# Six places in layer 1's ring of PSUM banks, shared with the transposes

### What is the reference?

```python
def _cin_layer(X0, Xi, W, b):
    H = W.shape[0]
    F0_, Fi = (X0.shape[1], Xi.shape[1])
    Wr = W.reshape(H, F0_, Fi)
    return jnp.einsum('hjk,bjd,bkd->bhd', Wr, X0, Xi) + b[None, :, None]
X0 = embedded_features
Xi = X0
res = []
for W, b in Ws:
    Xi = _cin_layer(X0, Xi, W, b)
    res.append(Xi.sum(axis=2))
return jnp.concatenate(res, axis=1)
...
h = jnp.concatenate([z, dense_ctx], axis=1)
h = jnp.maximum(h @ W_top1 + b_top1, 0.0)
h = jnp.maximum(h @ W_top2 + b_top2, 0.0)
y = h @ W_top3
```

### What was edited?

The ring has six places. Its users are listed in PE's order: the 160 banks of a block with the eight turns between them, 168 users, and user n takes place n % 6. A turn waits, as a bank does, until the user six before it has been read, and the bank six users after a turn waits until ACT has copied the turn out. In block 0 the first turns keep places of their own (`ps_t[r]` and `ps_t[4]`). In the last block, where four rows' turns and one fields' turn don't happen, their places stay empty and the next user waits for the one twelve before it. The top network's second layer uses the ring's places 4 and 5 in place of `ps_turn` and `ps_x1` for the first half, and `ps_x1` and place 0 for the second. No matmul, copy or DMA is added, taken away or moved in any engine's order.

```diff
-T_RING = 5
+T_RING = 6
...
+FIELD_TURN_AT = [CHUNK_SLOTS * c + X0_TURN_AT for c in range(CHUNKS)]
+RING_USERS = []
+for _p in range(SLOTS):
+    RING_USERS.append(("bank", _p))
+    if _p in FIELD_TURN_AT:
+        RING_USERS.append(("fields", FIELD_TURN_AT.index(_p) + 1))
+    if _p in TURN_AT:
+        RING_USERS.append(("rows", TURN_AT.index(_p)))
+assert len(RING_USERS) % T_RING == 0
+FIRST_FIELDS = 4
+
+
+def place_of(kind, x):
+
+    return RING_USERS.index((kind, x)) % T_RING
...
-        ps_turn = bank("ps_turn")
...
-        top2_banks = ((ps_turn, ps_x1), (ps_t[4], ps_t[0]))
+        top2_banks = ((ps_t[4], ps_t[5]), (ps_x1, ps_t[0]))
...
-            return ps_t[r] if once(k) and k == 0 else ps_turn
+            return ps_t[r] if once(k) and k == 0 else ps_t[place_of("rows", r)]
+
+        def fields_bank(k, c):
+
+            return ps_t[FIRST_FIELDS] if once(k) and k == 0 and c == 0 else ps_t[place_of("fields", c or CHUNKS)]
...
             def turn(k, r):
 
                 if r == 0:
-                    if not (once(k) and k == 0):
-                        pe.wait_ge(x0_t_set, CHUNKS * k)
                     pe.wait_ge(emb_in, 16 * F * (k + 1))
-                elif not (once(k) and k == 0):
-                    pe.wait_ge(x0_set, ETR * k + r)
+                if not (once(k) and k == 0):
+                    place_free(k - 1, "rows", r)
...
                 if u == X0_TURN_AT:
 
-                    if c == 0:
-                        pe.wait_ge(x0_set, ETR * (k + 1))
-                    else:
-                        pe.wait_ge(x0_t_set, chunk)
+                    if not (known and chunk == 0):
+                        place_free(k if c > 0 else k - 1, "fields", c or CHUNKS)
                     pe.wait_ge(copies_in[c % 2], 16 * COPIES * (2 * k + c // 2 + 1))
...
-            def bank_free(k, p):
-
-                so, qo = divmod(p - T_RING, BANKS)
-                go = TILES * k + so
-                if qo in ACT_BANKS:
-                    pe.wait_ge(act_scaled, len(ACT_BANKS) * go + ACT_BANKS.index(qo) + 1)
+            def read(k, kind, x):
+
+
+                if kind == "fields":
+                    pe.wait_ge(x0_t_set, CHUNKS * k + x + 1)
+                elif kind == "rows":
+                    pe.wait_ge(x0_set, ETR * (k + 1) + x + 1)
                 else:
-                    pe.wait_ge(dve_steps, DVE_UNITS * go + dve_units_before(qo + 1))
+                    so, qo = divmod(x, BANKS)
+                    go = TILES * k + so
+                    if qo in ACT_BANKS:
+                        pe.wait_ge(act_scaled, len(ACT_BANKS) * go + ACT_BANKS.index(qo) + 1)
+                    else:
+                        pe.wait_ge(dve_steps, DVE_UNITS * go + dve_units_before(qo + 1))
+
+            def place_free(k, kind, x):
+
+                n = RING_USERS.index((kind, x)) - T_RING
+                if n >= 0 and once(k) and k == BLOCKS - 1 and not has_user(n):
+                    n -= T_RING
+                if n >= 0:
+                    read(k, *RING_USERS[n])
+                elif not (once(k) and k == 0):
+                    read(k - 1, *RING_USERS[n])
+                elif RING_USERS.index((kind, x)) == FIRST_FIELDS:
+                    pe.wait_ge(x0_t_set, 1)
...
-                    if not (first and p < T_RING):
-                        bank_free(k, p)
+                    place_free(k, "bank", p)
                     w = FIELDS_OF[q] * H
-                    ps = ps_t[p % T_RING][:, 0:w]
+                    ps = ps_t[place_of("bank", p)][:, 0:w]
```

More of the change, by code:

```diff
@@ L507, in layer0 @@
                         x0_t[:, TPC * c:TPC * (c + 1), 0:F],
-                        ps_turn[:, :].rearrange("p (t j) -> p t j", t=TPC)[:, :, 0:F],
+                        fields_bank(k, c)[:, :].rearrange("p (t j) -> p t j", t=TPC)[:, :, 0:F],
                         ACT.Copy).then_inc(x0_t_set, 1)
@@ L574, in block_of @@
                             ins = act.activation(terms[:, s % 2, :, JB * n + x],
-                                                 ps_t[(BANKS * s + q) % T_RING][:, H * x:H * (x + 1)],
+                                                 ps_t[place_of("bank", p)][:, H * x:H * (x + 1)],
                                                  ACT.Copy, scale=x0_t[:, s, j:j + 1])
@@ L697, in block_of @@
                             to = terms[:, s % 2, :, ACT_UNITS + n % CHAINS] if n >= DVE_UNITS - CHAINS else mine
-                            t_j = ps_t[(BANKS * s + q) % T_RING][:, H * x:H * (x + 1)]
+                            t_j = ps_t[place_of("bank", p)][:, H * x:H * (x + 1)]
                             if n >= CHAINS or s > 0 or not first:
@@ L777, in layer0 @@
                 if u == X0_TURN_AT:
-                    if c == 0:
-                        pe.wait_ge(x0_set, ETR * (k + 1))
-                    else:
-                        pe.wait_ge(x0_t_set, chunk)
+                    if not (known and chunk == 0):
+                        place_free(k if c > 0 else k - 1, "fields", c or CHUNKS)
                     pe.wait_ge(copies_in[c % 2], 16 * COPIES * (2 * k + c // 2 + 1))
                     for t in range(TPC):
-                        ins = pe.transpose(ps_turn[:, P * t:P * t + PAIRS], x0_copies[:, c % 2, P * t:P * (t + 1)],
+                        ins = pe.transpose(fields_bank(k, c)[:, P * t:P * t + PAIRS], x0_copies[:, c % 2, P * t:P * (t + 1)],
                                            ident_sb[0:PAIRS, 0:PAIRS])
@@ L819, in layer2, with has_user, last_read @@
                     ins.then_inc(l2_done, 1)
-            def bank_free(k, p):
-                so, qo = divmod(p - T_RING, BANKS)
-                go = TILES * k + so
-                if qo in ACT_BANKS:
-                    pe.wait_ge(act_scaled, len(ACT_BANKS) * go + ACT_BANKS.index(qo) + 1)
-                else:
-                    pe.wait_ge(dve_steps, DVE_UNITS * go + dve_units_before(qo + 1))
+            def read(k, kind, x):
[3 more added lines that the diff above has]
+                    pe.wait_ge(x0_set, ETR * (k + 1) + x + 1)
+                else:
+                    so, qo = divmod(x, BANKS)
[14 more added lines that the diff above has]
+                    pe.wait_ge(x0_t_set, 1)
+            def has_user(n):
+                return RING_USERS[n][0] == "bank" or RING_USERS[n][0] == "fields" and RING_USERS[n][1] < CHUNKS
+            def last_read(place):
+                n = max(n for n in range(len(RING_USERS)) if n % T_RING == place and has_user(n))
+                read(BLOCKS - 1, *RING_USERS[n])
             def block_of(k, first, prepares):
@@ L910, in _ @@
             for m in range(TOP1 // P):
-                bank_free(BLOCKS - 1, SLOTS + m)
+                last_read(m)
                 top1(0, m)
@@ L918, in _ @@
             pe.wait_ge(top_lo, 6)
+            last_read(4)
+            last_read(5)
             for n in range(TOP1 // P):
@@ L923, in _ @@
                 top1(1, m)
-            bank_free(BLOCKS - 1, SLOTS + 4)
             for n in range(TOP1 // P - 1):
```

### What does the profiler show before the change?

How to read it: one execution, slowest core, us unless ns; L and a number is a source line. 1 busy time by engine, 2 the same in 40 slices (tenths; PEclk the granted TensorE clock), 3 DMA queues, 4 the chain that set the end, 5 groups by cost and what they waited for, 6 DMA issues and landing times. The chain is left out here.

```text
span 1355.4 us, 25867 instructions
## 1 busy us (share of the span) xinstructions
PE 1253.4 (92%) x5784; PEld 1009.7 (74%) x5784; DVE 1130.3 (83%) x2783; ACT 1070.6 (79%) x3052; POOL 880.2 (65%) x758
## 2 busy tenths in 40 slices
PE   0169999999999999999999999999999999999999
PEld 0047777887778877787778777787778877887777
DVE  2059989889987989889988889889988999989980
ACT  2138898788887898788987898878887899878971
POOL 7638858865787658865686748866686845434420
PEclk9959999999999999999999999999999999999999
DMA  6133213221321212221221213211222212211100
GB/s 224 19 89 82 63 47 76 62 52 33 79 70 41 62 46 72 58 51 39 70 73 42 58 39 78 62 47 47 56 73 52 58 36 82 61 45 46 35 16 1
DMA packets 76170, 79.43 MB, mean 59 GB/s; under 512 B 38667, under 2 KB 44939, under 8 KB 75478
## 3 DMA queue, kind: packets, MB, share of 16 engines
q1 hardware_dynamic: 66062, 75.68, 19.8%
q0 software_dynamic: 9984, 2.58, 2.5%
HBM read 11.72 MB, written 0.00 MB: 9 GB/s over the span
## 5 line engine op out<-in xcount | busy, mean ns | idle before, releaser
L574 ACT ACTIVATE terms<-ps_t,x_t 128x128 f32<-128x128 f32 x2560 | 870.1, 557 | 132.9 <-PE ps_t L843 69.6
L708 DVE SCALAR_TENSOR_TENSOR dve_sum<-ps_t,x_t,dve_sum 128x128 f32<-128x128 f32 x1920 | 547.9, 343 | 83.0 <-PE ps_t L843 77.6
L841 PE MATMUL ps_t<-w_hi,x_hi 128*128 128x512 f32 (+1 forms) x1280 | 527.6, 412 | 18.1 <-DVE terms L708 7.7
L843 PE MATMUL ps_t<-w_hi,x_lo 128*128 128x512 f32 (+1 forms) x1280 | 498.4, 389 | 0.0
L842 PE MATMUL ps_t<-w_lo,x_hi 128*128 128x512 f32 (+1 forms) x1280 | 498.2, 389 | 0.0
L287 POOL TENSOR_TENSOR z_lo<-z,z_hi 117x512 fp32r<-117x512 f32 x216 | 281.4, 1303 | 294.5 <-ACT z_hi L518 292.6
L683 DVE TENSOR_REDUCE x<-terms 128x64 f32<-128x1408 f32 x256 | 411.6, 1608 | 0.0
L404 POOL DMA_INDIRECT emb<-in_tbl,ids_cur x312 | 307.2, 985 | 76.2 <-issue 54.7
L841 PEld LDWEIGHTS ps_t<-w_hi,x_hi 128*128 128x128 f32 x1280 | 241.2, 188 | 89.1 <-DVE terms L708 20.8
L276 POOL TENSOR_TENSOR z<-x_shifted,x_copies 117x512 f32<-117x512 f32 x215 | 280.2, 1303 | 32.7 <-DMA x_shifted<-x 31.6
L843 PEld LDWEIGHTS ps_t<-w_hi,x_lo 128*128 128x128 f32 x1280 | 240.7, 188 | 51.3
(11 more groups left out here) (102 smaller groups left out, 560.3 us busy)
## 6 DMA issues: line engine op xcount, KB each, us to landing
x_shifted<-x SPq DMA_DIRECT2D x672, 78.0 KB
x_copies<-x SPq DMA_DIRECT2D x96, 78.0 KB
emb<-in_tbl,ids_cur POOLq DMA_INDIRECT x312
x_diag<-x_t SPq DMA_DIRECT2D x256, 9.8 KB
y_sb<-in_w SPq DMA_DIRECT2D x1, 2496.0 KB, 13.6
w_sb<-in_w SPq DMA_DIRECT2D x1, 2496.0 KB, 19.4
x<-x SPq DMA_DIRECT2D x8, 312.0 KB
x_diag<-in_mask SPq DMA_DIRECT2D x8, 160.0 KB, 3.0
```

Source lines behind the costliest of these rows:

```text
L574: ins = act.activation(terms[:, s % 2, :, JB * n + x], ps_t[(BANKS * s + q) % T_RING][:, H * x:H * (x + 1)], ACT.Copy, scale=x0_t[:, s, j: ...
L708: dve.scalar_tensor_tensor(to, t_j, x0_t[:, s, j:j + 1], b1_sb[:, :] if n == 0 else mine, ALU.mult, ALU.add).then_inc(dve_steps, 1)
L841: pe.matmul(ps, x1_hi[:, cols], w1_hi[:, js], start=True, stop=False)
L843: pe.matmul(ps, x1_lo[:, cols], w1_hi[:, js], start=False, stop=True).then_inc(bank_done, 1)
```

### How fast was the old version?

| what | value |
|---|---|
| time, median of 3 runs | 1356.95 us (1356.62 to 1358.53) |
| profiled execution's own time | 1357.53 us |
| its span in the profile | 1355.4 us |
| PE busy | 1253.4 us, 92% |
| DVE busy | 1130.3 us, 83% |
| ACT busy | 1070.6 us, 79% |
| POOL busy | 880.2 us, 65% |
| PE busy in 558 to 712 us | 151.1 of 154 us |
| DVE busy in 558 to 712 us | 138.4 of 154 us |
| ACT busy in 558 to 712 us | 131.0 of 154 us |

### What did the forecast say?

PE was taken to bound the kernel, so only its waits for bank space could go: 4 + 2 + 2.5, less about 1.5 that returns, is 7 us, giving 1350 us, with 1345 to 1356.5 as the range.

### What happened to the run time?

Run time went down by 0.79%.

| kernel | time, median | ratio to before, 95% interval |
|---|---|---|
| before | 1356.78 us (1356.26 to 1358.53) | |
| six places, first measurement | 1346.56 us (1345.44 to 1347.48) | 0.9921 [0.9909, 0.9933] |
| six places, second measurement | 1344.83 us (1344.25 to 1345.09) | 0.9909 [0.9892, 0.9925] |

The change took 10.2 us off, and 11.8 us in the second measurement, where the kernel before took 1356.65 us. The direction is right; the gain is larger than the 7 us predicted.

A forecast was written before the change was run, and what follows sets the result against it.

The forecast's parts named there:

- That PE is the bound and only its waits can be won: Inside the blocks PE is about 98% busy; only its waits for bank space, 21.8 us in all, can be won.
- That behind a turn the sixth place is used up by the turn, so those waits stay: Five banks behind each turn wait as before; short waits at slots 4, 84 and 124, about 3.6 us, stay.
- The wait at slot 6 for DVE's reading of slot 1: Slot 6 of each block, fields' turn between it and slot 1: the 5.0 us on DVE's sums stay.
- The term for the open ring: Banks not behind a turn, as slots 14 and 63: about 4 us of DVE terms' waits and 2 of ACT's go.
- The part that returns: Some of the won waits come back one bank later as ACT catches up; about 1.5 us off the sum.
- the wait of 0.93 us on ACT, put at slot 63: Open-ring wait of 0.93 us, placed at slot 63, said to go, with perhaps 0.2 coming back one bank later.
- The term for the rows' turns: Second rows' turn waits 0.94 us for ACT's copy of the first; some 0.4 of each goes, 2.5 us over seven.
- The strongest way to slower: Slots 7 and 92 each wait 0.5 us longer behind ACT's late turn copies: about 1361 us; slower by over 0.2%: 0.09.

### Why was the prediction right, and why the gain was larger?

**The main cause.** (A slot is one of a block's 160 banks, in order; a turn is a set of PE's transposes placed between two slots.) The kernel is 10.2 us faster (1356.78 to 1346.56 us, ratio 0.9921 [0.9909, 0.9933]; 11.8 us in a second measurement), and two thirds of it is the sixth place in the stretches of layer 1 in which no turn stands among the last six users. There PE may now run six banks ahead of DVE and ACT, not five. Making every bank wait again for the one five before it, with everything else of the change kept, took the time from 1344.83 to 1352.61 us, 7.8 us. The other third is that a rows' turn no longer waits for ACT's copy of the turn before it: with that wait alone put back the kernel took 1348.69 us, 3.9 us more. With both back it took 1356.4 us, which is the time before (1356.65).

**Where the five places ran out, and why.** Most of it, 5.0 us, lies at slots 10 to 14, with the restarts behind them, of the five blocks that follow a jump back in the loop. DVE comes late into them. In those five blocks alone the interval from slot 13 to 14 read 1.3 us; it read 0.7 in the other three, and in all eight with six places. Timeline of DVE, kernel after: the last two multiply-adds of one block, then the first of the next.

```profile
696.25 0.79 DVE L730 SCALAR_TENSOR_TENSOR terms<-ps_t,x_t,dve_sum 128x128 f32<-128x128 f32 x2
700.16 0.35 DVE L730 SCALAR_TENSOR_TENSOR dve_sum<-ps_t,x_t,b_sb 128x128 f32<-128x128 f32 x1 [3.12 <-PE ps_t L888]
```

Timeline of PE there: the last matmul of slot 1, for which the second of these rows waited by name.

```profile
694.71 0.40 PE L888 MATMUL ps_t<-w_hi,x_lo 128*128 128x512 f32 x1
```

It ended at 695.11, long before DVE was free at 697.04, so the 3.12 us are not a wait for PE. In the kernel before the same gap is 2.7 to 3.0 us; there, and at two of the five places in the kernel after, it is put down to an ACT copy for a later chunk. That copy isn't the cause either: at one return of the kernel after, DVE went on a microsecond before the copy began (timelines of DVE and of ACT, kernel after).

```profile
545.21 0.35 DVE L730 SCALAR_TENSOR_TENSOR dve_sum<-ps_t,x_t,b_sb 128x128 f32<-128x128 f32 x1 [2.75 <-PE ps_t L888]
...
546.23 0.39 ACT L528 ACTIVATE x_t<-ps_t 128x156 f32<-128x156 f32 x1
```

The gap stands at each of the five returns in the loop, in both kernels, and not where the code runs on without one (into blocks 1 and 7). So it goes with DVE's way back to the loop's head; no row shows what DVE does in it. With that lateness five places stalled PE at slots 6, 10 and 14; with six, of these only slot 6 is left. The rest of the two thirds: 0.19 us at slot 131 of five blocks and 0.1 for each restart, a stall of 1.1 us at slot 61 of one block, and 1.3 us in the last block, where DVE and ACT carry the top network's preparations too.

**That PE is the bound and only its waits can be won: right.** PE was busy 98% inside the blocks and no instruction changed; the blocks, first bank to last, shortened from 1215.4 to 1205.3 us, and what lies outside them moved by about half a us.

**That behind a turn the sixth place is used up by the turn, so those waits stay: right.** In the loop's blocks the waits at slots 4, 84 and 124, just behind a fields' turn, are 0.17 to 0.18 us in both kernels; in the last block those at 84 and 124 are 0.55 and 0.65 us, in both too. The wait at slot 6 for DVE's reading of slot 1 also stayed, 0.93 to 1.2 us before and 1.1 to 1.4 us after (timeline of PE, kernel after):

```profile
697.09 0.50 PE L886 MATMUL ps_t<-w_hi,x_hi 128*128 128x512 f32 x1 [0.18 <-DVE terms L730]
...
701.34 0.51 PE L886 MATMUL ps_t<-w_hi,x_hi 128*128 128x512 f32 x1 [1.34 <-DVE dve_sum L730]
```

It no longer totals 5.0 us only because PE itself came late in two of the five passes.

**The term for the open ring, 4 us of DVE's waits and 2 us of ACT's, less about 1.5 that returns: right mechanism, too small.** It made 4.5 us, and the run with that distance put back shows 7.8. What failed is that it took the idle time that the trace shows as the stall. Of the shown idle time even less went than forecast, 2.6 us of DVE's (the last block's 0.55 and 0.65 us, behind a fields' turn, were counted in and stayed) and 2.0 us of ACT's. But from start to start, in slots 9 to 158 without the rows' turns, the intervals that became shorter did so by 11.0 us. PE's rows overlap by 0.17 us, so the 0.46 us at slot 14 were 0.62; 0.17 to 0.19 us at slots 10 and 131 were not shown at all; and each stall's restart added 0.1. The part that returns was right: other intervals became 1.4 to 1.6 us longer, most of it in the last block (0.5 us at slot 132 alone) and 0.2 to 0.3 us behind the stall at slot 61. In slots 9 to 15 nothing returned: DVE was late by one gap and had spare time to catch up, so one more place was enough. One reading was also off: the wait of 0.93 us on ACT, put at slot 63, stands at slot 61 and in one block only; it was counted among ACT's total, so the sum did not suffer.

**The term for the rows' turns, 0.4 us in each of seven blocks, 2.5 us: nearly right, it is 3.9.** At slot 92 the interval fell from 2.19 to 1.73 us, 0.46 us a block and 3.3 us over seven, since the turn's own matmuls now run before the wait and the rest of the wait, 0.31 to 0.45 us, stands behind them. The remainder is 0.1 us a block at slot 100: the turn in front of it had waited for the one before it, a stall too short to be shown.

**The strongest way to slower, banks stalling behind ACT's late copies of turns:** only slot 92 waits on such a copy, 2.8 us over seven blocks, and that is less than the 6.5 us that the turns waited for ACT's copies before. Slot 7 has to wait for the copy of a fields' turn, and follows slot 6 by 0.7 to 0.8 us in both kernels.

**A cost that nobody expected took part of it back.** At two of the five returns to the loop's head PE stood 1.6 to 2.3 us longer (its interval from slot 159 to slot 0 read 2.15 to 2.84 us in place of 0.52) with more instruction fetching, which the profile before did not have. In the kernel after, a block entered so has no stall at slot 6, for DVE's lateness is then hidden, so only part of such a stall is lost. From slot 159 to slot 8, summed over the blocks, the six-place kernel took 3.7 us more than before in its first profile and 1.25 us more in its second; the run with both waits put back, which had two such stalls as well, took 0.4 us less. So the net cost is not fixed by these runs, and whether the change brought it is open. Part of the difference between the two profiles is TensorE's clock: behind one stalled return of the first, and behind none of the second, the granted clock was 0.50, the lower level of 1.2 GHz, from about 543 to 546 us. PE had stood idle for 2.2 us and then been busy for 1.7 us at full clock. From slot 0 to slot 4 it took 4.8 us there, against 3.3 in the second profile. The clock is the third figure from the end of these rows (busy times in two windows of the kernel after, the second behind its other stalled return):

```profile
543.00:544.00 1.00, 1.00 (x6) 0.91 (x5) 0.00 (x0) 1.00 (x4) 0.00 (x0) 0.50 0.34 75
...
1001.00:1003.00 2.00, 1.93 (x11) 1.62 (x12) 1.57 (x4) 0.93 (x4) 1.70 (x2) 1.00 0.32 72
```

**How much of the hit is luck.** The direction and the places of the gain follow from the forecast's mechanism. That 1346.6 us falls inside a range that began at 1345 owes something to two errors that work against each other: the waits were read too small, and the new stalls at the returns were not foreseen. By the intervals the ring and the rows' turns together won 13.4 to 13.7 us, and the entries of the blocks gave 1.25 to 3.7 us of it back.

### What carries over to other kernels?

Size a ring by the longest lateness of its readers, not by their mean load: DVE was idle one sixth of the time, and still one gap of 3 us at a loop's head used up five places of 0.7 us. A buffer kept for rare work can join the ring if the rare users take places in its order; then count which banks really gain a place, as the ones just behind such a user don't. When an engine's rows overlap, measure stalls from start to start.

### What did the runs show of the hardware?

- DVE lost 2.7 to 3.1 us at each return to the head of its loop, with work waiting for it at least in the last 2 us of each gap (profiles of the kernel before and after). The profile put the gap down to an ACT copy at six of these ten returns and to PE at four; at one of them DVE went on 5.0 us after that matmul of PE had ended, and at another 1.0 us before the ACT copy began.
- Instruction fetches depend on the pass. One queue's packets go with PE's stalls and are taken here to be PE's. In the profile before, that queue (19 packets) was silent from about 380 us to 1160 us, that is, for several whole passes of the loop, and PE went through its returns at 0.52 us, the interval that it has in straight code. In the first profile of the kernel after it was active again in two more stretches, from about 540 us and from about 1000 us, and each began with one of the two stalls of 2.0 to 2.3 us. Over six profiles the packets were 19, 28 or 37 for 0, 1 or 2 stalls, of 0.9 to 2.3 us each.
- TensorE's granted clock fell to 0.50 behind one of the four stalled returns of the six-place kernel's two profiles, for about 3 us, and matmuls of 512 columns then started 0.43 us apart in place of 0.23.
- The Trainium skill, page "Runtime: NRT & Kernel Launch", section "Instruction fetch mechanics", says that a taken branch to a page which is not in the current window forces a fetch before execution goes on. The stalled returns agree, with 9 packets each. It also says that there is no instruction cache that benefits from spatial locality; in the silent passes, though, PE ran whole loop bodies again, jumps included, without a packet on this queue, so here a pass was served from what had been fetched before, and the measurement decides.
